# Four gated decoder layers: unread matrix products at five stage heads and in the first attention, fewer spread transfers, and last projections two batches ahead

### What does this kernel compute?

```python
# first attention: 8 heads of 8 channels, windows of 128
qh, kh, vh = Wq @ q + bq, Wk @ k + bk, Wv @ v + bv          # 512 -> windows of 128
attn = softmax(where(mask > 0, qh.T @ kh / sqrt(8), -1e9))
x = x + tanh(g_xattn[0]) * (Wo @ gelu(attn @ vh) + bo) * mask

# last attention: 32 query heads share 8 key and value heads of 16 channels
h = rmsnorm(layernorm(x)) * ln_w
q, k, v = h @ wq.T, ctx @ wk.T, ctx @ wv.T                  # 512x512, 512x128, 512x128
attn = softmax(q @ k.T / 4)
x = x + tanh(g_xattn[3]) * ((attn @ v) @ wo.T)

# last feed-forward part: inputs rounded in blocks of 32 to 6 bits, weights to 4
gate, up = mxq(layernorm(x)) @ mxq(w_gate).T, mxq(layernorm(x)) @ mxq(w_up).T   # 512 -> 1376
x = x + tanh(g_ffn[3]) * mxq(silu(gate) * up) @ mxq(w_down).T
```

### What does the change do?

A new helper issues matrix products whose result nobody reads. It is called in `layernorm_all` with transposes (three stages: the second and third feed-forward parts and the last attention), at the head of the second attention, in the last feed-forward part, and in the first attention. There the number of spread transfers falls from 16 to 8 a batch, the large load of `x` is issued ahead of the first spread, and VectorE's normalization work is dealt out over all four maxima. In the last attention the projections no longer write channels twice; six transfers a batch spread them instead, and they are computed two batches ahead. Its loops over batches are unrolled.

```diff
+def kept_busy(chip, out, count):
+    width = out.shape[-1]
+    moving = chip.ident16[:, :].rearrange("p (a n) -> p a n", a=1).broadcast_to([P, width // P, P])
+    for _ in range(count):
+        chip.nc.tensor.matmul(out.rearrange("p (a n) -> p a n", n=P), chip.ident16[:, :], moving, start=True, stop=True,
+                              skip_group_check=True)
...
@@ layernorm_all, TensorE
+                    kept_busy(chip, ps[:, 1, :], 12)
                     for u in range(2):
                         pe.wait_ge(sem["h_ready"], base["h_ready"] + u + 1)
@@ first attention
-        spread = lambda b: 8 * 16 * (b // 2 + 1)
+        spread = lambda b: 4 * 16 * (b // 2 + 1)
...
-                for i in range(3):
+                for i in range(4):
                     lo, hi = X_PARTS[i]
                     sp.dma_start(chip.x[:, lo:hi, :], x_in[:, lo:hi, :]).then_inc(s_xl[i], 16)
...
+                def query_rows(b, t):
+                    for r in range(2):
+                        sp.dma_start(qk[r:P:2, b, t, :], hl[32 * t:32 * t + 32, b % 2, :, :])\
+                          .then_inc(s_qk[b % 2][t], 16)
+
+                def key_rows(b, t, part):
+                    row = hl[64 + 32 * t:96 + 32 * t, b % 2, part, :].rearrange("p (a n) -> p a n", a=1)
+                    sp.dma_start(qk[part:P:2, b, 2 + t, :], row.broadcast_to([32, 2, D])).then_inc(s_qk[b % 2][t], 16)
+
                 def spread_rows(b):
-                    s = b % 2
+                    sp.wait_ge(s_raw, b + 1)
                     for t in range(2):
-                        for part in range(2):
-                            if t == 0:
-                                sp.wait_ge((s_raw, s_lo)[part], b + 1)
...
-                                    sp.dma_start(qk[r:P:4, b, 2 * kind + t, :], hl[at:at + 32, s, part, :])\
-                                      .then_inc(s_qk[s][t], 16)
+                        key_rows(b, t, 0)
+                    sp.wait_ge(s_lo, b + 1)
+                    for t in range(2):
+                        query_rows(b, t)
+                        key_rows(b, t, 1)
 
                 spread_rows(0)
-                lo, hi = X_PARTS[3]
-                sp.dma_start(chip.x[:, lo:hi, :], x_in[:, lo:hi, :]).then_inc(s_xl[3], 16)
...
@@ proj(b), first attention, TensorE
+                    if b >= 2:
+                        kept_busy(chip, pproj[:, :], 4)
                     nc.tensor.matmul(pproj[:, :], wqk[:], h_n[:, b, :], start=True, stop=True).then_inc(s_proj, 1)
...
+                kept_busy(chip, pd[:, :], 8)
                 proj(0)
+                kept_busy(chip, pd[:, :], 4)
                 proj(1)
...
+                kept_busy(chip, pd[:, :], 8)
                 for m in range(4):
                     scores(0, m)
+                    kept_busy(chip, pd[:, :], 4)
                 maxima_as_rows(0)
+                kept_busy(chip, pd[:, :], 3)
...
@@ first attention, VectorE
                 for m in range(4):
                     maxima(0, m)
-                    if m < 2:
-                        stats(4 + 2 * m)
-                        stats(5 + 2 * m)
-                        normalized(4 + 2 * m)
-                        normalized(5 + 2 * m)
+                    stats(4 + m)
+                    if m:
+                        normalized(3 + m)
                 maxima_cast(0)
+                normalized(7)
@@ second attention, TensorE
+                kept_busy(chip, py[:, :], 20)
                 pe.wait_ge(s_c, 3)
@@ last attention: queries and keys are laid out once
-    q, k, v = KT * HEADS3 * 2 * HD3, KT * KV3 * 2 * HD3, KT * KV3 * HD3
+    q, k, v = KT * HEADS3 * HD3, KT * KV3 * HD3, KT * KV3 * HD3
...
+                def spread(b):
+                    s, t = b % 2, b % 3
+                    sp.wait_ge(s_qhi, b + 1)
+                    for c in range(NC):
+                        sp.dma_start(qhi[:, t, c * QG * P:(c + 1) * QG * P], twice(qsrc[64 * c:64 * c + 64, s, 0, :]))\
+                          .then_inc(s_spk[t], 16)
+                    sp.wait_ge(s_klo, b + 1)
+                    for c in range(NC):
+                        sp.dma_start(k4[:, t, c * P:(c + 1) * P], ksrc[64 * c:64 * c + 64, s, :, :])\
+                          .then_inc(s_spk[t], 16)
+                    sp.wait_ge(s_qlo, b + 1)
+                    for c in range(NC):
+                        sp.dma_start(qlo[:, t, c * QG * P:(c + 1) * QG * P], twice(qsrc[64 * c:64 * c + 64, s, 1, :]))\
+                          .then_inc(s_spl[t], 16)
...
                     for u in tiles:
                         for k in range(KT):
-                            mm = nc.tensor.matmul(pa[:, u // QG, (u % QG) * P:(u % QG + 1) * P],
-                                                  wq[:, k, u * P:(u + 1) * P], hb(b)(k),
+                            mm = nc.tensor.matmul(pa[:, 0, u * P:(u + 1) * P], wq[:, k, u * P:(u + 1) * P], hb(b)(k),
                                                   start=(k == 0), stop=(k == KT - 1))
...
+                def step(b):
+                    n, further = b + 1, b + 2
+                    before, last = b > 0, b == NB - 1
+                    scores_t(b, 0)
+                    if further < NB:
+                        queries(further, range(0, 2))
                     weights_transposed(b, 0, first=not before)
-                    scores_t(b, s, 1)
-                    if not last:
-                        queries(n, range(4, 8))
+                    scores_t(b, 1)
+                    if further < NB:
+                        queries(further, range(2, 4))
                     weights_transposed(b, 1)
-                    if not last:
-                        keys(n)
+                    if further < NB:
+                        keys(further)
...
@@ last feed-forward part, TensorE
                     mm.then_inc(s_xp, 1)
+                    if not first:
+                        after(pe, s_hid, b * 3)
+                        kept_busy(chip, pu[:, 2, 0:P], 8)
                     after(pe, s_xt, b + 1)
...
                 def hidden_transposed(b):
+                    if not isinstance(b, int) or b:
+                        after(pe, s_x, b)
+                    kept_busy(chip, pd[:, 0:P], 16)
                     after(pe, s_hq, b + 1)
                     for half in range(2):
                         if half:
+                            kept_busy(chip, pd[:, 0:P], 12)
                             after(pe, s_ht, b * 3 + 5)
...
                 def down(b):
+                    kept_busy(chip, pd[:, 0:P], 8)
                     after(pe, s_ht, b * 3 + 7)
```

More of the change, by code:

```diff
@@ L2241, in l3_attention_loads @@
     own = lambda g: a["l3_wo"][64 * (g % 2):64 * (g % 2) + 64, g // 2, :].rearrange("(i d) o -> d i o", d=HD3)
-    keys = a["l3_wk"].rearrange("p k (g c) -> p (k g) c", g=KV3)[:, :, 0:2 * HD3]
+    keys = a["l3_wk"].rearrange("p k (g c) -> p (k g) c", g=KV3)[:, :, 0:HD3]
     return [(raw_queries, a["l3_wq"], landed),
@@ L2258, in l3_queries_laid_out @@
     for k in range(KT):
[L2259 to L2263, removed]
+        src = raw[:, k, :].rearrange("p (g i d) -> p i g d", g=KV3, i=HEADS3 // KV3)
+        dst = wq[:, k, :].rearrange("p (i g d) -> p i g d", g=KV3, i=HEADS3 // KV3)
+        nc.gpsimd.tensor_scalar(dst, src, lnw[:, k:k + 1], None, ALU.mult)
 L3W = 7696
@@ L2359, in l3_attention @@
         head4 = sb("head4", [P, QG])
-        lowk = sb("low_k", [P, 2])
         ones32 = sb("ones32", [P, 2, 32])
         cs = sb("ctx_b", [P, KT, P])
[L2363 to L2366, removed]
+        qhi = sb("q_hi", [P, 3, NQ * P], F16)
+        qlo = sb("q_lo", [P, 3, NQ * P], F16)
+        qsrc = sb("q_parts", [P, 2, 2, QG * P], F16)
+        ksrc = sb("k_parts", [P, 2, 2, P], F16)
+        k4 = sb("k_split", [P, 3, NC * P], F16)
         v32 = sb("v_pad", [P, 2, KV3 * 32])
@@ L2388, in l3_attention @@
         s_khi = sem("k_hi_ready")
-        s_k4 = sem("k_split_ready")
+        s_klo = sem("k_lo_ready")
+        s_spk = [sem(f"q_hi_and_k_spread_{t}") for t in range(3)]
+        s_spl = [sem(f"q_lo_spread_{t}") for t in range(3)]
         s_v = sem("v_ready")
@@ L2414, in l3_attention, with _ @@
         pm, py = ps("mix", [P, D]), ps("y", [P, D])
-        pk, pv_, pn = pm[:, 0:2 * P], pm[:, 2 * P:3 * P], pm[:, 3 * P:4 * P]
+        pk, pv_, pn = pm[:, 0:P], pm[:, 2 * P:3 * P], pm[:, 3 * P:4 * P]
         with nc.Block() as block:
+            @block.sync
+            def _(sp):
+                twice = lambda rows: rows.rearrange("p (a n) -> p a n", a=1).broadcast_to([64, 2, QG * P])
+                def spread(b):
[12 more added lines that the diff above has]
+                          .then_inc(s_spl[t], 16)
+                for b in range(NB):
+                    spread(b)
             @block.gpsimd
@@ L2419, in _ @@
                 rounded.constants(pool)
-                with pool.Fori(0, NB) as b:
+                for b in range(NB):
                     rounded.rstd(pool, b, b)
```

(121 more changed lines are left out.)

16 lines of the change are left out of this document (5 added, 11 removed).

### Where does the old version spend its time?

One profiled execution on the slowest core, in us unless ns is written; L12 is line 12 of the kernel. 1 busy time (PEld: TensorE's weight loads), 2 busy tenths in 40 slices (PEclk: granted clock), 3 DMA queues, 4 the chain that ended last, 5 costly groups with the idle time before them and its releaser, 6 DMA issues. The chain is left out here.

```text
span 1597.8 us, 24571 instructions
## 1 busy us (share of the span) xinstructions
PE 1389.4 (87%) x8581; PEld 781.1 (49%) x8589; DVE 979.2 (61%) x1515; ACT 319.8 (20%) x638; POOL 109.0 (7%) x134
## 2 busy tenths in 40 slices
PE   2999859999999976998899999999695799995665
PEld 1566524444444445446556666555344566652332
DVE  4344488787771236322877777777463457677886
ACT  1233311111213022101112112111101232331221
POOL 3004060000000000000000000000023000000000
PEclk9999979999999997999999999999798899998787
DMA  4222010110102028000000000000400000000000
GB/s 127 56 65 81 4 60 20 40 39 20 34 0 86 0 33 161 4 0 12 23 28 22 18 22 27 22 27 22 119 0 1 1 1 0 0 0 0 13 20 20
DMA packets 61597, 49.19 MB, mean 31 GB/s; under 512 B 41184, under 2 KB 45536, under 8 KB 60896
## 3 DMA queue, kind: packets, MB, share of 16 engines
q1 hardware_dynamic: 60528, 47.00, 10.8%
q10 hardware_dynamic: 1008, 1.35, 0.3%
HBM read 42.04 MB, written 2.10 MB: 28 GB/s over the span
## 5 line engine op out<-in xcount | busy, mean ns | idle before, releaser
L1085 DVE TENSOR_SCALAR f_side<-f_chunk 128x1536 f16<-128x1536 f32 x165 | 149.1, 958 | 45.4 <-PE f_sum L920 44.1
L920 PE MATMUL f_sum<-f_side,f_diag 128*128 128x512 f16 x495 | 121.8, 386 | 7.5 <-POOL f_diag L854 4.5
L1785 PEld LDWEIGHTS a_ps_b<-h_all,weights_a 128*128 128x128 f32 x768 | 90.4, 196 | 14.4 <-issue 12.5
L1785 PE MATMUL a_ps_b<-h_all,weights_a 128*128 (+1 forms) x768 | 93.3, 281 | 2.0 <-POOL a_ones L1741 2.0
L1865 PE MATMUL a_ps_y<-weights_a,a_o_t 128*128 128x512 f32 x192 | 89.2, 603 | 2.3 <-DVE a_v L1975 1.4
L920 PEld LDWEIGHTS f_sum<-f_side,f_diag 128*128 128x128 f16 x495 | 47.5, 99 | 87.6 <-issue 46.6
L939 PE MATMUL f_gate<-h_all,f_w_t 128*128 128x512 f32 (+1 forms) x176 | 87.5, 597 | 0.0
L939 PE MATMUL f_up<-h_all,f_w_t 128*128 128x512 f32 (+1 forms) x176 | 79.6, 592 | 0.0
L682 DVE TENSOR_REDUCE a_neg_max<-a_sa 128x8 f32<-128x1024 f32 x32 | 39.1, 1222 | 62.3 <-PE a_sa L481 62.1
L996 PE MATMUL f_sum<-weights_a 128*128 128x512 f32 (+1 forms) x176 | 75.7, 592 | 0.0
L2435 PE MATMUL a_ps_a<-h_all,weights_a 128*128 (+1 forms) x512 | 63.9, 286 | 2.5 <-DVE a_sel L2680 2.5
(11 more groups left out here) (343 smaller groups left out, 2513.4 us busy)
## 6 DMA issues: line engine op xcount, KB each, us to landing
f_chunk<-in_l_w SPq DMA_DIRECT2D x30, 256.0 KB, 3.0
weights_a<-a_hi_lo SPq DMA_DIRECT2D x128, 32.0 KB, 1.9
weights_a<-in_l_wgu SPq DMA_DIRECT2D x16, 232.0 KB
weights_a<-in_l_wq SPq DMA_DIRECT2D x48, 64.0 KB, 2.4
weights_a<-in_l_wo SPq DMA_DIRECT2D x16, 192.0 KB, 8.9
weights_a<-in_l_wd SPq DMA_DIRECT2D x16, 192.0 KB, 3.1
ctx_tr<-in_ctx_tr SPq DMA_DIRECT2D x4, 512.0 KB, 4.9
out_x<-x_res SPq DMA_DIRECT2D x8, 256.0 KB, 2.0
```

The source lines that it names most:

```text
L920: mm = nc.tensor.matmul(psum[:, j, :], diag[:, k, :], side[:, k % RING, j * D:(j + 1) * D], start=(k == 0), stop=(k == LEVELS - 1), skip_g ...
L1085: nc.vector.tensor_scalar(side[:, k % RING, :], wch[:, u, :], bounds[k], steps[k][0], ALU.is_le if k < ZERO else ALU.is_gt, ALU.mult).then ...
L1785: mm = nc.tensor.matmul(pb[:, u % 2, g * P:(g + 1) * P], wq_of(k, u, g), h_t[:, k, bass.ds(b * P, P)], start=(k == 0), stop=(k == KT - 1))
```

### How long did it take before?

| | |
|---|---|
| median of 3 runs | 1594.31 us (1590.4 to 1605.76) |
| the profiled execution | 1599.5 us, its span 1597.8 us |
| TensorE matmul busy | 1389.4 us, 87% of the span |
| VectorE busy | 979.2 us, 61% |
| ScalarE busy | 319.8 us, 20% |
| granted TensorE clock, mean | 0.942 of full speed |

### What did the forecast say?

The prediction took TensorE to bound the last attention, the largest part. Its terms (last attention, start, unread products' cost, heads, end) summed as 32 + 9 - 5 + 4 + 5 = 45 us less, so 1549 us, range 1530 to 1570.

### Faster or slower?

Run time went down by 4.9%.

The changed kernel takes 1514.36 us (median of 4 runs, 1513.64 to 1516.11) against 1592.36 us; the ratio is 0.9505, with a 95% interval of 0.9436 to 0.9575. The forecast was 1549 us: 45 us less were added up, and by medians it became 78. The profiled execution took 1516.11 us, its span 1514.4 us.

The account below looks back on a forecast made before the run.

Parts of the forecast that it names:

- 4 us were forecast: First attention stage: 9 us less at its start, against 5 us of cost for unread products.
- The step that failed: First attention: 24 unread products of 512 columns, at 0.22 us each, cost 5 us since TensorE is already at full clock.
- The start: First attention: load of x first, half the transfers and statistics dealt out give 9 us less.
- The last attention: Last attention: halved projections save 39 us over eight batches; 3 us for the first spread and 4 us come back, leaving 32.
- The halved projections: Last attention: two query pieces of 3.84 us and keys of 2.01 us, together 9.7 us a step, become half.
- 4 us for less TensorE work on the wait for the maxima: Last attention: with less TensorE work per step, scores wait longer for the maxima, costing 4 us.
- The stage heads: Four stage heads: unread products fill waits and real ones behind run at higher clock, 1 us each, 4 us less.
- The last feed-forward part: Last feed-forward part: full clock saves 3 us at the last down projection and 2 us in earlier batches.
- The term for the middle batches: Last feed-forward part: the batches before the last down projection save 2 us more.
- The last wait: End of the last feed-forward part: VectorE waits 8.23 us for the down projection at half clock; full clock saves 3 us.

### Why was the prediction right in direction and wrong in size?

**The main cause of what was missed is TensorE's clock in the first attention.** A step of that stage is the work of one batch. In the profiled execution of the kernel before, its steps ran at 1.2 GHz until 177 us; in the changed kernel they ran mostly at 2.4 GHz. Seven steps took 139.5 us before and 101.9 us after, and with the 11.4 us of the start the stage fell from 208.0 to 158.9 us, where 4 us were forecast. Between the two profiled spans lie 83.4 us. Against the 45 us that were added up the steps gave 42.6 us more (37.6 less instead of 5 more), the start 2.4 and the last feed-forward part 5.2 more, the last attention with its head 9.2 and the other three heads 2.8 less.

**The step that failed** was the sentence that the unread products of the first attention "stand in steps where TensorE is full and already at full clock". It rested on the profile's granted clock, 1.00 in the windows up to 180 us, and led to a cost of 5 us and to no gain in the steps. The same trace held the contradiction: products of 128 columns started 0.107 us apart, which is 1.2 GHz, where the changed kernel has 0.057 us. The trace has no record of the level ahead of 177.4 us, and the column shows 1.00 for what was not recorded. Had the starts been read, the forecast would have needed a case in which the clock rises, worth up to 8 us a step as measured afterwards (20.43 against 12.35 us). That the change would bring this about could not be read from the trace before.

**The unread products in the first attention** did not cause the gain where they were added. There are two sets: four products of 512 columns in each of six batches, and some ahead of the first step. With none of them in the changed kernel the seven steps still took 102.0 us, and the time was 1519.8 us instead of 1514.4; with only one of the two sets removed it was 1512. In the kernel before, the products per batch alone brought the time from 1593.1 to 1568.6 us, ratio 0.9914 (0.9873 to 0.9955). So a forecast of a cost of 5 us had the wrong sign there, and in the changed kernel their price or worth does not show in the medians. What the products per batch seem to bring is steadiness: the changed kernel's four executions lie within 2.5 us and those without the other set within 10.6, while without the products per batch 2 of 10 executions took 1538 and 1541 us.

**What raised the clock in the new order is narrowed down and not settled.** It is not the unread products, by the run without them. It is not the halved spread by itself: 8 transfers a batch instead of 16, put alone into the kernel before, left it at 1590.8 us and, in its profile, at steps of 20.43 us. What remains is the new order, the earlier load of x with VectorE's normalization dealt out over the four maxima, alone or with the halved spread: it puts the first step at 27 instead of 39 us. Neither part of it was tried alone. The instructions of a step are the same, and its slow form has the same length, 19.1 us for the first step in both orders.

The level also differs between executions of one kernel. The kernel before took anything from 1569 to 1610 us in 45 executions, while 26 executions of kernels with the new order took 1507 to 1541 us. For 41 of the 45 the mean granted clock is on record. Of these, the 34 below 1600 us go with the clock: the mean is 0.920 to 0.929 up to 1579 us, with one at 0.934, and 0.906 to 0.911 above 1593 us. The seven above 1602 us read 0.935 to 0.940, though they are the slowest; this is what a low level that no record holds would give, as in the profiled execution. So most of the spread is likely TensorE's level, though it was read from means and not tested. The Trainium skill says of the gate, in "TensorE: Matmul & The Clock Gate", section "What's actually happening", that its window runs freely and that the same kernel therefore measures differently from run to run. The spread of 41 us fits that; but the section speaks of the warm-up at a kernel's start and puts its cost under 1% of a typical span, where these executions differ by 2.6% and the low level lasted 177 us. That 24 of the 26 executions in the new order lie between 1507 and 1526 us was seen and not explained.

**The start** was forecast at 9 us and gave 11.4: half the transfers, and no wait of 6.97 us for x.

**The last attention** was forecast at 32 us and gave 23.8, or 33 with the 1 us of its head. The halved projections cost what was said, 2.05 instead of 3.84 us for a piece of the queries. But the first step can start only 38.2 us into the stage, 1.8 us later than before, the end grew by 1.2 us, and the seven steps between, 34 us shorter by the projections alone, gave 26.8. They fell from 25.8 us to 20.5 to 22.3 us, two of them to only 24. Two things took the rest. First, TensorE's scores got a new wait, for VectorE to finish the split of the next queries (`a_q_parts`): 0.9 us in the third of the seven steps and 2.2 us in each of the next three. The forecast had put 4 us for less TensorE work on the wait for the maxima, which did not grow. Second, in each of the two long steps the clock fell to 1.2 GHz for 3.4 us. These are the windows of the fourth to the sixth step, with the same instructions in each:

```profile
1260.87:1283.20 22.33, 19.45 (x172) 10.96 (x174) 17.50 (x25) 7.81 (x16) 0.56 (x1) 1.00 0.12 27
1283.20:1307.15 23.95, 21.07 (x172) 11.89 (x176) 17.60 (x25) 7.81 (x16) 0.55 (x1) 0.93 0.11 26
1307.15:1331.07 23.92, 21.04 (x172) 11.88 (x175) 17.60 (x25) 7.81 (x16) 0.55 (x1) 0.93 0.11 26
```

A step at 0.93 takes 1.6 us more than the one at 1.00. The old form of the stage shows the same: 25.9 us at 1.00, and 27.4 and 27.5 us in two traces where a step reads 0.94. The profiled execution of the kernel before had none of these in its later steps; in the four other traces with the old form the stage took 252.0 to 255.5 us instead of 249.3, so the gain against them is 26 to 30 us, nearer the forecast.

**The stage heads** were forecast at 1 us each. The five stages between took 1000.3 and 1000.1 us, so nothing adds up, but over all eleven traces the three heads there differ. The second feed-forward part takes 105.5 to 106.6 us without the unread products and 104.3 to 105.0 with them, the third 74.3 to 74.9 and 73.0 to 73.6: about 1 us each, as forecast. The second attention, with 20 products at its head, takes 46.0 to 47.2 us without and 46.7 to 47.0 with them, by medians 0.9 us more.

**The last feed-forward part** was forecast at 5 us and gave 10.2. The mechanism was right: with its unread products taken out of the changed kernel the stage took 140.3 us instead of 129.4, at a mean granted clock of 0.78 instead of 0.92. The term for the middle batches was too small. TensorE's longer work put a wait of 0.7 or 1.8 us into each step of VectorE, and steps of 14.8 and 15.9 us became 14.0 us, about 1.3 us a batch where 0.3 was counted. The last wait gave 2.3 us, near the 3 of the forecast.

### What carries over to other kernels?

Take TensorE's clock from the distance of equal products in the timeline, not from the clock column alone, and do so above all at the start of a trace: here the column was blank ahead of the first recorded level, at 177.4 us, and read as 1.00. An engine that is busy all the time may still run at half speed, and then the stage holds more than its waits. When executions of one kernel spread by several per cent, compare what the steps of its profile would be at either clock before a change is priced, and set a stage's gain against more than one trace. Unread products had their clearest effect where VectorE set the pace and, with TensorE at the higher clock, no longer had to wait for it (10.9 us in the last feed-forward part).

### What did the runs show that was not expected?

- TensorE stayed at 1.2 GHz from 39 to about 177 us although it was busy for 134.67 of the 135 us from 40 to 175 us. Of its 1524 products there, 930 use 32 rows or one row of the array.
- The same instructions in the same order raised the clock at 47 us in one kernel and left it low in another, with the first step 19.1 us long in both.
- One kernel spread over 41 us between executions (1568.9 to 1610.5 us, 45 executions), and four unread products in each of six batches brought that down to 12 us (10 executions).
- The granted clock of a trace reads 1.00 ahead of its first record, and the slowest executions of one kernel can so show the highest mean clock (0.935 to 0.940 above 1602 us, 0.904 to 0.929 for 33 of the 34 below 1600 us).
